# A perceiver block whose cross-attention keys are kept as plain transposed tiles and scored in four row groups, with the pieces of each quarter put in a new order

### Which function is being tuned?

```python
def _L0_xattn_ref(input, encoded_features, Wq, bq, Wkv, bkv, Wo, bo):   # H = 16, D = 32
    q = (input @ Wq + bq).reshape(b, tq, H, D).transpose(0, 2, 1, 3)
    kv = (encoded_features @ Wkv + bkv).reshape(b, tk, 2, H, D).transpose(2, 0, 3, 1, 4)
    k, v = (kv[0], kv[1])
    scores = jnp.einsum('bhqd,bhkd->bhqk', q, k) / math.sqrt(D)
    attn = jax.nn.softmax(scores, axis=2)          # over the 128 queries
    out = jnp.einsum('bhqk,bhkd->bhqd', attn, v)
    out = out.transpose(0, 2, 1, 3).reshape(b, tq, H * D)
    return out @ Wo + bo

x = x + _L0_xattn_ref(_layernorm(x, axis=-1), ctx_1024, ...)
x = x + _L0_attn_ref(_layernorm(x, axis=-1), ...)   # 4 local heads, 12 causal linear heads, T = 128
x = x + _L0_ffn_ref(_layernorm(x, axis=-1), ...)    # operands quantised to fp6 in blocks of 32
return x
```

### Which lines change?

The planes, their zeroing and all copies into them are gone. The high and low parts of a key tile stay in `kT_hi` and `kT_lo`, as ScalarE and VectorE write them, and those of the queries in `q_hi` and `q_lo`. The scores of a head are now 3 products x 4 blocks of 128 keys, each a float32r matmul with 32 rows of weights and 128 columns; the four heads lie in the four row groups of the array and write four PSUM banks, one for each head. A quarter's slots now belong to heads and not to key blocks, and its 48 matmuls are issued together, behind the last exponential of the quarter before (in the last three quarters in two halves). After them come the V piece, the T piece, the mix of the quarter before, and the K piece. ScalarE splits the T piece between the second and the third slot, and the K piece behind the fourth. One K, one V and one T piece move from the prologue into the first quarter; the order of VectorE follows; attention weights are loaded once, earlier, and no longer again for batch element 1; the slots of the later layers are renumbered.

```diff
 def plan_pieces():
...
+    plan = []
+    for q in range(QUARTERS):
+        u, m = divmod(q, C)
+        if m == 0:
+            first, t, next_t = u, C - 1, u + 1
         else:
...
+            first, t, next_t = u + 1, m - 1, u + 2
+        pieces = []
+        if q == 0:
+            pieces += [("V", n, 0) for n in range(1, C - 1)]
+        if first < UNITS:
+            pieces.append(("V", t, first))
+        if q in W_AT:
+            pieces.append(("W", W_AT.index(q), None))
+        if next_t < UNITS:
+            pieces.append(("T", t, next_t))
+        if first < UNITS:
+            pieces.append(("K", t, first))
+        plan.append(pieces)
+    return plan
...
+W_AT = (5, 9, 13, 17)
...
+PROLOGUE = ([("T", c, 0) for c in range(C)] + [("K", m, 0) for m in range(C - 1)] + [("T", c, 1) for c in range(C - 1)]
+            + [("V", 0, 0)])
...
+T_SPLIT = [UT - 1] + [1] * (QUARTERS - 1)
+
+PAIRED = QUARTERS - C + 1
...
-        kS = sb("kS", [P, C, PLANES, UK], F32R)
...
+        kT_hi = sb("kT_hi", [P, C, UK], F32R)
+        kT_lo = sb("kT_lo", [P, C, UK], F32R)
+        q_hi = sb("q_hi", [P, B, C, TQ], F32R)
+        q_lo = sb("q_lo", [P, B, C, TQ], F32R)
...
-            for n, w, place in zip("oqkv", (xWo, aWq, aWk, aWv), (wo_sb, aWq_sb, aWk_sb, aWv_sb)):
-                sp.dma_start(place[1], weight(w)).then_inc(w_loaded[n, 1], 16)
+            sp.dma_start(over_wkv[:], weight(xWo)).then_inc(wo_loaded[1], 16)
...
             def exps(g):
-                q, t = divmod(g, UT)
+                q, j = divmod(g, HG)
                 act.wait_ge(maxed, g + 1)
-                if t == 0 and q >= 2:
+                if j == 0 and q >= 2:
                     act.wait_ge(mixed, B + q - 1)
-                for j in range(HG):
-                    ins = nc.scalar.activation(ex[:, q % 2, t, j], score[t][:, j * TQ:(j + 1) * TQ], ACT.Exp,
+                for t in range(UT):
+                    ins = nc.scalar.activation(ex[:, q % 2, t, j], score[j][:, t * TQ:(t + 1) * TQ], ACT.Exp,
                                                bias=negmax[:, t, j:j + 1], accum_out=sums[:, q % 2, t, j:j + 1])
                 ins.then_inc(exped, 1)
 
             for g in range(ALL_SLOTS):
...
+                q, t = divmod(g, UT)
                 exps(g)
...
+                for kind, index, u in PLAN[q]:
+                    if kind == "T" and t == T_SPLIT[q]:
+                        split_T(index, u)
+                    if kind == "K" and t == UT - 1:
                         split_K(index, u)
...
-                k = slice(t * P, (t + 1) * P)
-                for plane in range(PLANES):
-                    ins = nc.tensor.matmul(score[t][:, plane * TQ:(plane + 2) * TQ], kS[:, m, plane, k], qS[b][:, m, plane],
-                                           start=plane == 0, stop=True, skip_group_check=True)
-                ins.then_inc(scored, 1)
...
+                pe.wait_ge(drained, NUM["K", m, u] + 1)
+                if q:
+                    pe.wait_ge(exped, HG * (q - 1) + heads.stop)
...
+                for t in range(UT):
+                    for kT, qT, first in ((kT_hi, q_hi, True), (kT_hi, q_lo, False), (kT_lo, q_hi, False)):
+                        for j in heads:
+                            ins = nc.tensor.matmul(score[j][:, t * P:(t + 1) * P],
+                                                   kT[head_rows(j), m, t * P:(t + 1) * P], qT[head_rows(j), b, m],
+                                                   start=first, stop=kT is kT_lo)
+                            if t == UT - 1 and kT is kT_lo:
+                                ins.then_inc(scored, 1)
...
+            for q in range(QUARTERS):
+                if q < PAIRED:
+                    scores(q, range(0, HG))
+                    feed(q, "V" if q == 0 else "VWT")
+                    later_layers(slot_of(q, 0))
+                else:
+                    scores(q, range(0, HG // 2))
+                    later_layers(slot_of(q, 0))
+                    scores(q, range(HG // 2, HG))
+                if q:
+                    mix(q - 1)
+                later_layers(slot_of(q, 1))
+                if q == 0:
+                    feed(q, "WT")
+                later_layers(slot_of(q, 2))
+                feed(q, "K")
+                later_layers(slot_of(q, 3))
...
+            last = QUARTERS - 1
+            for q in range(QUARTERS):
+                if q and q < PAIRED:
+                    reciprocal_sums(q - 1)
+                if q == 1:
+                    drain(q - 1, "T")
+                maxima(slot_of(q, 0))
+                if q:
+                    drain(q - 1, "K")
+                later_layers(slot_of(q, 0))
+                maxima(slot_of(q, 1))
+                if q >= PAIRED:
+                    reciprocal_sums(q - 1)
+                later_layers(slot_of(q, 1))
+                maxima(slot_of(q, 2))
+                drain(q, "V", slice(0, 1))
+                later_layers(slot_of(q, 2))
+                maxima(slot_of(q, 3))
+                drain(q, "V", slice(1, None))
+                if q in W_AT:
+                    drain_W(W_AT.index(q))
+                if q:
+                    drain(q, "T")
+                later_layers(slot_of(q, 3))
```

More of the change, by code:

```diff
@@ L35, with slot_of @@
 ROUND = 1.5 * 2.0 ** 20
-PLANES = 3
-K_COPIES_FIRST, K_COPIES = 6, 8
-Q_COPIES_FIRST, Q_COPIES = 4, 12
 WARM_UP = 10
-def slot_of(u, m, t):
-    return SLOTS * u + C * m + t
+def slot_of(q, t):
+    return UT * q + t
 def plan_pieces():
[L49 to L53, removed]
-        else:
[L56 to L71, removed]
@@ L74 @@
+    return plan
+W_AT = (5, 9, 13, 17)
 PLAN = plan_pieces()
[L75 to L77 removed]
+PROLOGUE = ([("T", c, 0) for c in range(C)] + [("K", m, 0) for m in range(C - 1)] + [("T", c, 1) for c in range(C - 1)]
+            + [("V", 0, 0)])
+ORDER = PROLOGUE + [p for pieces in PLAN for p in pieces]
 NUM = {piece: n for n, piece in enumerate(ORDER)}
@@ L79 @@
 HI = {piece: n for n, piece in enumerate(p for p in ORDER if p[0] in "TK")}
-K_NUM = {piece: n for n, piece in enumerate(p for p in ORDER if p[0] == "K")}
-K_ORDER = [p for p in ORDER if p[0] == "K"]
 W_DRAINED = NUM["W", C - 1, None] + 1
 LAST_OF_WKV = max(NUM[p] for p in ORDER if p[0] in "KV") + 1
+T_SPLIT = [UT - 1] + [1] * (QUARTERS - 1)
+PAIRED = QUARTERS - C + 1
 QUANT_STEPS = 13
-QUANT_SLOTS = [g for g in range(3, ALL_SLOTS) if g % 8 != 5][:QUANT_STEPS * C]
-QUANT_AT = {g: divmod(n, QUANT_STEPS) for n, g in enumerate(QUANT_SLOTS)}
+QUANT_SLOTS = [UT - 1] * 4 + [slot_of(q, t) for q in range(1, QUARTERS) for t in (1, 3, 3)]
@@ L90 @@
+QUANT_AT = {}
+for n, g in enumerate(QUANT_SLOTS[:QUANT_STEPS * C]):
+    QUANT_AT.setdefault(g, []).append(divmod(n, QUANT_STEPS))
 FIRST_QUANT = 5
@@ L92 @@
 BIAS_STEP = 14
[L95 to L117, removed]
+ROWS_OUT = slot_of(16, 3)
+CROSS = (slot_of(16, 3), slot_of(17, 1))
+RESIDUAL = slot_of(17, 3)
+NORMALISE = slot_of(18, 0)
+NORM_T, NORM_T_OUT = slot_of(18, 1), slot_of(18, 2)
+LQK, LQK_OUT = slot_of(18, 3), slot_of(19, 0)
+GQK = (slot_of(19, 1), slot_of(19, 3))
+GK_EXP, G_SHIFT, G_EXP, G_SOFT = slot_of(20, 0), slot_of(20, 1), slot_of(20, 2), slot_of(20, 3)
+LVGV, LVGV_OUT = slot_of(21, 0), slot_of(21, 3)
+DOTS, DOTS_MASK, DOTS_EXP, DOTS_SOFT = slot_of(22, 0), slot_of(22, 3), slot_of(23, 0), slot_of(23, 3)
+KV, KV_OUT = slot_of(23, 0), slot_of(23, 3)
+GQ_T, GQ_T_OUT = slot_of(24, 0), slot_of(24, 1)
+DOTS_T, DOTS_T_OUT = slot_of(24, 2), slot_of(24, 3)
+LOC, LOC_OUT = slot_of(25, 0), slot_of(25, 1)
+GLOB, GLOB_OUT = slot_of(25, 2), slot_of(25, 3)
+SELF = (slot_of(26, 0), slot_of(26, 2))
+FFN_AT = [slot_of(26, 3)] * 4 + [slot_of(27, 1)] + [slot_of(27, 3)] * 2
+FFN_AT += [slot_of(28, 1), slot_of(28, 2), slot_of(28, 3), slot_of(28, 3)]
+FFN_AT += [slot_of(q, t) for q in (29, 30) for t in range(UT)]
+QUANT_T, QUANT_T_OUT = slot_of(31, 0), slot_of(31, 1)
+ROWS_1 = (slot_of(30, 0), slot_of(31, 0))
+CROSS_1 = (slot_of(30, 2), slot_of(31, 2))
+LATER_LOADS = (2, 6, 10, 14)
 TAIL_SIGNALS = (
@@ L181, in perceiver_block @@
         small = sb("small", [P, 8, 16])
[L184 to L187, removed]
+        w_out = sb("w_out", [P, C, E])
+        aWq_sb = sb("aWq_sb", [P, C, E])
+        aWk_sb = sb("aWk_sb", [P, C, E])
+        aWv_sb = sb("aWv_sb", [P, C, E])
         lk_blocks = sb("lk_blocks", [P, LH, TQ])
[L189 to L194, removed]
         with ExitStack() as until_projected:
@@ L238, in perceiver_block @@
         bank_of = {("T", c, 0): (proj[0], proj[1], score[2], score[3])[c] for c in range(C)}
-        bank_of.update({("T", c, 1): (proj[0], score[0], score[1], proj[1])[c] for c in range(C)})
+        bank_of.update({("T", c, 1): score[c - 1] for c in range(1, C - 1)})
         for n, piece_key in enumerate(p for p in ORDER if p not in bank_of):
@@ L269, in perceiver_block @@
         rows_loaded, abo_loaded, fw_loaded = (sem(n) for n in ("rows_loaded", "abo_loaded", "fw_loaded"))
```

(171 more changed lines are left out.)

153 lines of the change are left out of this document (39 added, 114 removed).

### What does the profiler show before the change?

One profiled execution on the slowest core, in us unless ns is written; L12 is line 12 of the kernel. 1 busy time (PEld: TensorE's weight loads), 2 busy tenths in 40 slices (PEclk: granted clock), 3 DMA queues, 4 the chain that ended last, 5 costly groups with the idle time before them and its releaser, 6 DMA issues.

```text
span 391.4 us, 7606 instructions
## 1 busy us (share of the span) xinstructions
PE 360.9 (92%) x2693; PEld 287.7 (74%) x2693; DVE 236.7 (60%) x435; ACT 253.2 (65%) x1160; POOL 56.8 (15%) x61
## 2 busy tenths in 40 slices
PE   8968999999999999999999999999999945687994
PEld 8847788888888888888868868888777833445473
DVE  2646566877777787787556446566535773536092
ACT  3424678887877788788758867798666983615000
POOL 7030011111121111111202111111111131110020
PEclk9998999999999999999999999999999975898599
DMA  7965341474436446734556367233333259200000
GB/s 249 371 160 161 76 141 29 104 213 101 116 96 190 107 101 204 204 97 108 174 172 206 83 194 265 53 90 90 87 88 81 57 136 343 87 28 0 2 0 27
DMA packets 28838, 49.79 MB, mean 127 GB/s; under 512 B 4728, under 2 KB 9088, under 8 KB 27904
## 3 DMA queue, kind: packets, MB, share of 16 engines
q1 hardware_dynamic: 28784, 49.30, 43.9%
q10 hardware_dynamic: 16, 0.00, 0.0%
HBM read 23.60 MB, written 0.52 MB: 62 GB/s over the span
## 4 chain that ended last, share of the span: by engine, by line
PE 79%; DVE 7%; SPq 4%; ACT 3%; DMA 3%; issue 3%; POOL 0%; POOLq 0%; DVEq 0%; ACTq 0%
PE score L777 11%; PE att L784 7%; PE proj L704 7%; PE proj L705 7%; PE proj L703 7%; PE proj L694 6%; PE proj L696 6%; PE proj L695 6%; PE proj L685 4%; SPq L338 3%; PE score L751 2%; PE score L718 2%; PE proj L908 2%; DMA over_wkv<-in_L_xattn_Wo 1%; ACT ex L626 1%
## 5 line engine op out<-in xcount | busy, mean ns | idle before, releaser
L626 ACT ACTIVATE ex<-score,negmax 128x128 f32<-128x128 f32 x512 | 180.7, 372 | 53.8 <-DVE negmax L1258 52.6
L1258 DVE TENSOR_REDUCE negmax<-score 128x4 f32<-128x512 f32 x128 | 87.5, 685 | 69.7 <-PE score L777 69.2
L626 ACT ACTIVATION_READ_ACCUMULATOR ex<-score,negmax 128x1 f32 x512 | 107.8, 211 | 0.0
L437 POOL TENSOR_TENSOR vn<-v,rsums 128x512 f32<-128x512 f32 x31 | 37.0, 1192 | 246.0 <-DVE rsums L1269 246.0
L694 PE MATMUL proj<-ctxT_hi,wkv_hi 128*128 128x512 f32 x128 | 50.8, 397 | 0.0
L696 PE MATMUL proj<-ctxT_hi,wkv_lo 128*128 128x512 f32 x128 | 50.6, 395 | 0.0
L695 PE MATMUL proj<-ctxT_lo,wkv_hi 128*128 128x512 f32 x128 | 50.5, 395 | 0.0
L703 PE MATMUL proj<-wkv_hi,ctxT_hi 128*128 128x512 f32 x128 | 50.3, 393 | 0.0
L705 PE MATMUL proj<-wkv_hi,ctxT_lo 128*128 128x512 f32 x128 | 50.3, 393 | 0.0
L704 PE MATMUL proj<-wkv_lo,ctxT_hi 128*128 128x512 f32 x128 | 50.3, 393 | 0.0
L777 PE MATMUL score<-q1S,kS 128*128 128x256 f32 x192 | 37.6, 318 | 1.7 <-DMA kS<-k_lo 1.7
(11 more groups left out here) (235 smaller groups left out, 449.1 us busy)
## 6 DMA issues: line engine op xcount, KB each, us to landing
kS<-k_hi SPq DMA_DIRECT2D x128, 64.0 KB, 2.0
kS<-k_hi SPq DMA_DIRECT2D x64, 128.0 KB, 2.4
raw<-in_ctx SPq DMA_DIRECT2D x7, 1024.0 KB, 5.8
kS<-k_lo SPq DMA_DIRECT2D x56, 128.0 KB, 2.3
raw<-in_ctx SPq DMA_DIRECT2D x2, 512.0 KB, 5.0
ex<-in_L_xattn_Wkv SPq DMA_DIRECT2D x2, 512.0 KB, 6.2
v<-in_L_xattn_Wq SPq DMA_DIRECT2D x1, 1024.0 KB, 9.9
ex<-in_L_xattn_Wkv SPq DMA_DIRECT2D x1, 1024.0 KB, 9.6
```

What stands on the lines that cost most here:

```text
L437: nc.gpsimd.tensor_tensor(vn[:, q % 2].rearrange("p t (j d) -> p t j d", j=HG), v[:, u % 2, :, m * P:(m + 1) * P].rearrange("p t (j d) -> ...
L626: ins = nc.scalar.activation(ex[:, q % 2, t, j], score[t][:, j * TQ:(j + 1) * TQ], ACT.Exp, bias=negmax[:, t, j:j + 1], accum_out=sums[:, ...
L1258: nc.vector.tensor_reduce(negmax[:, t], score[t][:].rearrange("p (j q) -> p j q", j=HG), AX.X, ALU.max, negate=True).then_inc(maxed, 1)
```

### How long did it take before?

| | |
|---|---|
| median of 3 runs | 392.37 us |
| the profiled execution's own time | 393.26 us |
| its span in the trace | 391.4 us |
| PE (TensorE matmul) busy | 360.9 us (92%) |
| ACT (ScalarE) busy | 253.2 us (65%) |
| DVE (VectorE) busy | 236.7 us (60%) |
| mean granted TensorE clock | 0.956 of full |
| share of the chain that ended last: PE | 79% |
| copies into `kS` (DMA issues) | 248 |

### What was expected?

In the 29 quarters TensorE was the bound before, then the four-bank loop at 8.3 us a quarter; gains of 11 us there, 3 in the prologue and 8 at the end gave 392 - 22 = 370 us, range 358 to 408 us.

### Did it help?

Slower: a run takes 2.0% more time than it did.

The changed kernel takes 399.02 us (median of four, 396.71 to 401.99), the kernel before 393.46 us beside it (390.87 to 397.5): the ratio is 1.0199, with a 95% interval of 1.0137 to 1.0262. It became slower by 1.4 to 2.6%; the forecast was 370 us.

The account below looks back on a forecast made before the run.

Parts of the forecast that it names:

- the scores of a quarter: Quarters with projections: twelve rounds of four concurrent 128-column matmuls take 0.7 us by columns, where scores took 1.4 us.
- The loop over four banks: Banks freed together: scores, first maximum, sixteen exponentials, T split, signals and waits sum to 8.1 us; estimated 8.3 us a quarter.
- the sum of 7.9 us for TensorE: TensorE's need in a quarter with projections after the change, with scores at 0.7 us; the sum before was 8.6 us.
- The quarters with projections: The 29 quarters where the change acts most: 0.4 us less each, some 11 us of gain.
- The prologue: Start of the kernel: it loses copies and waits, about 3 us of gain.
- The last three quarters: Behind the last key piece, up to the last cross projection: 30.6 us with 7.97 us of reload waits; 8 us gain counted.
- a closing chain: Behind the last key piece: 4 us after ten slots at 1.38 us, together 18 us.
- The other side as forecast: Narrow matmuls or weight loads don't overlap or cost more: 425 us at 0.233 us a round; slower by over 1%: 0.26.

### Why was the prediction wrong?

**The main cause: a row group saves no weight load.** The change cut each score matmul from 256 to 128 streamed columns and ran four at once, one in each group of 32 rows of the array. The forecast priced such a round of four by its streamed columns, 0.06 us, and so the scores of a quarter at 0.7 us instead of 1.4 us. This is the step that failed: in the changed kernel a round is 0.112 us, nearly as long as the 0.117 us of the whole-array matmul of 256 columns that it replaced, and the twelve rounds take 1.49 us with the change-over to the next piece. It is the load of the weights: with 64, 128 and 256 columns streamed the round was 0.112, 0.112 and 0.12 us, and with 64 columns of weights in place of 128 (which leaves out the scores of half the keys) it was 0.06 us. That last edit alone brought the kernel from 399.0 to 373.6 us in a single run, near the forecast of 370 us. It kept the number of instructions, and rounds of two heads in the last quarters were 0.112 us apart as well, so it isn't that number. The loads of four row groups do run beside each other, but together they last as long as a load of 128 rows: before the first V matmuls, loads of 128 x 128 are 0.11 us apart too. The Trainium skill ("TensorE: Matmul & The Clock Gate", Weight-path perf modes) says that a weight load scales with its column count and not with its bytes; the runs agree on the columns, with 0.112 us for 128 and 0.06 us for 64, and none of them changes the bytes of an element. The same page of the Trainium skill (Part 3, Measured speedup vs the span model) puts four row groups at 3.07 times for 512 streamed columns; no run here streams 512 in row groups, and with 128 a round costs what one whole-array matmul of 256 did.

**What decided the sign.** With the scores put back to twelve whole-array matmuls of 256 columns (they then mix the four heads, so that this measures only the cost), and all else of the change kept, the kernel took 382.4 us against 394.7 us for the kernel before. So the new order without copies of keys is worth 12 us, and the row groups cost 17 us, which made the change slower: 7 us in the quarters with projections, where the change-overs between row groups and the whole array make TensorE 0.2 us a quarter slower, and 9 us in the last three quarters.

**The loop over four banks.** The forecast was that freeing all four banks together closes a loop of 8.1 us (8.3 us with allowance) for a quarter, longer than TensorE's 7.9 us, and so sets the time. That was wrong, though a number came close by luck. With rounds of 0.06 us a clean quarter took 8.26 us, but there the banks were free 0.4 to 0.5 us before TensorE came back to them, so the loop takes 7.9 us or less and TensorE needs 8.26 us: the sum of 7.9 us for TensorE had left out some 0.3 us of change-overs. In the changed kernel TensorE needed 8.89 us, and between 60 and 300 us it waited 1.6 us for exponentials in all.

**The quarters with projections.** 11 us of gain were forecast. Net of 6.2 us of pieces that moved in from the prologue, the stage became 11 us longer (284.5 - 6.2 against 267.3 us): 7 us by the row groups and 4 us by the order. Of these 4 us, 1.5 us are the waits behind the four pieces of feed-forward weight, where TensorE needs a bank that VectorE hasn't emptied yet; where the rest goes wasn't traced.

**The prologue.** 3 us were forecast. The first scores came 14.1 us earlier, 7.9 us net of the moved pieces; this term was sized too low. Two waits of TensorE there are gone, 3.4 us for VectorE's work on the planes of keys and 1.7 us for the normalised input.

**The last three quarters.** 8 us of gain were forecast for the weights that no longer have to be reloaded, with the stage reckoned by its exponentials and a closing chain alone. That wait of 7.97 us did go, but the stage grew from 30.5 to 33.6 us. The forecast put the scores and the mixes between the slots of this stage at nothing, and they stand in its chain. In two halves a round of two heads costs what a round of four does, and the first maximum can't start before all twelve rounds of its half are done; with the whole array it starts after three matmuls. So the chain holds 9.8 us of scores in the changed kernel and 2.0 us with whole-array scores, whose stage took 24.4 us: 7.9 us of the 9 us. The clock is part of it. TensorE waited 3.0 us for GpSimd's scaled values; at about 323 us the granted clock fell to 0.50, that is 1.2 GHz, and it came back at 346 us only; meanwhile a round took 0.21 us and a mix 1.9 us. Twelve rounds in the chain took 1.5 us before that and 2.8 us after it, so an estimate from these rows puts about 4 us of the 9.8 us on the clock. It fell in other kernels too: with whole-array scores in parts of the stage, and back for good at about 324 us; in the kernel before from 318 to 331 us, of which TensorE spent 8 us waiting for the weights. Issuing four heads at once instead of the halves gained nothing (399.5 us): the first maximum still comes behind twelve rounds. Filling the waits held the clock at 0.97 to 1.00 from 322 to 338 us and shortened the stage by 2.6 us in its profile, although the fillings held up the three mixes by 5.7 us together. How much of the 9 us is the clock was not measured apart, and why it stayed low behind row groups and not behind whole-array matmuls stays open.

**The other side as forecast.** The prediction did name weight loads of 128 columns as the way to a slower kernel, and 388 us if a round cost 0.117 us. The round cost that, and the kernel took 399 us. The last three quarters, 3 us of loss in place of 8 us of gain, are as much as the 11 us between them; the quarters with projections, 11 us of loss where 388 us leaves room for about 7, and the prologue, 5 us better than forecast, nearly cancel.

### What carries over to other kernels?

Price a float32r matmul of this kind by the longer of its streamed columns and its weight columns, here 0.12 us for 256 streamed and 0.112 us for 128 weight columns: 48 matmuls of 32 x 128 weights and 128 columns cost as much as twelve of 128 x 128 and 256. Fewer weight columns did cut the price (0.06 us for 64); fewer streamed columns did not. By this price row groups could gain with longer streams, and so could a swap of the operands that puts the short side into the weights; no run shows either. Ask also when the first result is complete: matmuls that finish together hold up the engine that reads them, which costs nothing where TensorE is the bound and cost most of 9 us where it wasn't. If a change brings a new matmul form and a new order, measure them apart: here one was worth 12 us and the other cost 17 us.

### What did the runs show of the hardware?

- Weight loads of float32r: with 32 rows of weights in each of four groups, 0.112 us for 128 columns and 0.06 us for 64. For 128 columns it was the same in two groups, and 0.11 us between two loads of 128 rows.
- In row groups 64, 128 and 256 streamed columns cost the same to 0.01 us a round (0.112, 0.112 and 0.12 us).
- Between row groups and the whole array the next load isn't hidden: about 0.1 us at each change (the second V matmul starts 0.34 us behind the first, and the others 0.23 us behind one another).
- At a granted clock of 0.50 a round was 0.214 us, against 0.112 us at 1.00. TensorE counted as busy nearly throughout from 330 to 346 us (15.9 of 16 us), with the clock at 0.50 all the while.
